# Residuals and half turns on TensorE, layernorm's Newton step on VectorE, later steps of a batch on another PSUM bank

### What does this kernel compute?

```python
h = _L0_tok_ref(x, ...)                       # conv1d, 64 -> 128 channels, 9 taps, bias; (8, 256, 128)
h = h + _L0_attn_ref(_layernorm(h), ...)
h = h + _L0_ffn_ref(_layernorm(h), ...)       # mean over tokens -> softmax -> best of 16 experts
h = h + _L1_attn_ref(_layernorm(h), ...)      # softmax attention, 8 heads of 64
h = h + _L1_ffn_ref(_layernorm(h), ...)       # two of 8 experts

def _layernorm(x, eps=1e-05):
    m, v = mean(x), var(x)
    return (x - m) / sqrt(v + eps)

def _fourier_attention(x, w_qkv, w_proj, b_proj, paramR):     # 8 heads of 16
    diff = q[:, :, :, None, :] - k[:, :, None, :, :]
    near0 = abs(diff) < 1e-08
    safe = where(near0, 1.0, diff)
    s = where(near0, R, sin(R * safe) / safe)
    a4 = prod(s, axis=-1) ** 4
    attn = a4 / (sum(a4, axis=-1) + 1e-06)
    out = einsum('bhqk,bhkd->bhqd', attn, v)
    return out @ w_proj.T + b_proj
```

### What was edited?

The residuals of the pieces were subtractions on GpSimd in SBUF (`first_left`, `third_piece`); now TensorE sums identity times the argument and minus identity times the pieces so far in bank 7 (`rest`), and ScalarE casts the second and the third piece from there (`next_piece`). The reduction by half turns was one VectorE operation in SBUF; now TensorE makes it in bank 7 with a diagonal of -pi (`reduce_args`), and VectorE clips from PSUM. Of the layernorms "in" and "ffn" GpSimd keeps the addition of eps and the power (`inverse_std`); five operations of the Newton step and the scale go to VectorE in three parts. A batch's projection, gate and expert write to bank 6 instead of bank 7; both their halves stand at one place, and the expert's steps come later. The two diagonals for the new matmuls (-pi and -1) are made by ScalarE at the start.

```diff
@@ GpSimd
-            def first_left(b, s):
-                pool.wait_ge(piece_made[s][0], b + 1)
-                nc.gpsimd.tensor_tensor(left[s][:, :, :], arg[s][:, :, :], piece[s][0][:, :, :], ALU.subtract).then_inc(left_made[s], 1)
-            def third_piece(b, s):
...
-                nc.gpsimd.tensor_tensor(piece[s][2][:, :, :], left[s][:, :, :], piece[s][1][:, :, :],
-                                        ALU.subtract).then_inc(piece_made[s][2], 1)
+            def inverse_std(k, b):
...
+                nc.gpsimd.tensor_tensor(lnw[k][:, 0, :], agg[k][:, :, 1], eps_col[:, :], ALU.add).then_inc(s, 1)
+                pool.wait_ge(s, 6 * b + 1)
+                nc.gpsimd.tensor_tensor(lnw[k][:, 1, :], lnw[k][:, 0, :], pow_col[:, :], ALU.pow).then_inc(s, 1)
@@ def side(u):
-                    if step == 4:
-                        layer_scale("in", ahead)
-                    if step == 11:
-                        first_left(ahead, 1)
-                    if step == 13:
-                        third_piece(ahead, 1)
-                        first_left(ahead, 0)
-                    if step == 15:
-                        third_piece(ahead, 0)
+                if 0 < ahead < B and step == 3:
+                    inverse_std("in", ahead)
...
-                    if step == 10:
-                        layer_scale("ffn", behind)
+                if 0 <= behind < B and step == 10:
+                    inverse_std("ffn", behind)
@@ ScalarE
-            def second_piece(b, s):
-                act.wait_ge(left_made[s], b + 1)
-                wait(act, piece_out[s][1], 32 * b)
-                nc.scalar.copy(piece[s][1][:, :, :], left[s][:, :, :]).then_inc(piece_made[s][1], 1)
+            def next_piece(b, s, p):
+                act.wait_ge(rest_made[s], 2 * b + p)
+                wait(act, piece_out[s][p], 32 * b)
+                nc.scalar.copy(piece[s][p][:, :, :], bank[SIDE].rearrange("p (s t) -> p s t", s=2)).then_inc(piece_made[s][p], 1)
@@ def side(u, place):
-                    if at == (12, 3):
-                        second_piece(ahead, 1)
-                    if at == (12, 4):
+                    if at in ((11, 3), (12, 3)):
+                        next_piece(ahead, 1, at[0] - 10)
+                    if at == (14, 1):
                         first_piece(ahead, 0)
-                    if at == (14, 1):
-                        second_piece(ahead, 0)
+                    if at in ((15, 1), (15, 4)):
+                        next_piece(ahead, 0, 1 + at[1] // 4)
@@ VectorE
-            def reduce_args(b):
-                dve.wait_ge(whole, b + 1)
-                wait(dve, left_made[0], b)
-                nc.vector.scalar_tensor_tensor(arg[0][:, :, :], turns[:, :, :], -PI, arg[1][:, :, :],
-                                               ALU.mult, ALU.add).then_inc(arg_step, 1)
+            def layer_scale(k, b, part):
+                w, m = lnw[k], agg[k][:, :, 0]
+                ve, y, t, t2, nmr, r, t3 = (w[:, i, :] for i in range(7))
+                q, n = ln_step[k], 6 * b
+                if part == 0:
...
+                    nc.vector.tensor_tensor(t, ve, y, ALU.mult).then_inc(q, 1)
+                    dve.wait_ge(q, n + 3)
+                    nc.vector.tensor_tensor(t2, t, y, ALU.mult).then_inc(q, 1)
+                elif part == 1:
+                    dve.wait_ge(q, n + 4)
+                    nc.vector.tensor_scalar(t3, t2, -0.5, 1.5, ALU.mult, ALU.add).then_inc(q, 1)
+                    dve.wait_ge(q, n + 5)
+                    nc.vector.tensor_tensor(r, t3, y, ALU.mult).then_inc(q, 1)
+                else:
+                    dve.wait_ge(q, n + 6)
+                    nc.vector.scalar_tensor_tensor(nmr, m, -1.0, r, ALU.mult, ALU.mult).then_inc(ln_ready[k], 1)
             def clip_args(b):
-                dve.wait_ge(arg_step, b + 1)
-                nc.vector.tensor_scalar(arg[0][:, :, :], arg[0][:, :, :], HALF_PI, -HALF_PI, ALU.min, ALU.max).then_inc(arg_made[0], 1)
+                dve.wait_ge(args_reduced, b + 1)
+                wait(dve, rest_made[0], 2 * b)
+                nc.vector.tensor_scalar(arg[0][:, :, :], bank[SIDE].rearrange("p (s t) -> p s t", s=2), HALF_PI, -HALF_PI,
+                                        ALU.min, ALU.max).then_inc(arg_made[0], 1)
@@ def side(u, place):
-                    if at == (12, 1):
-                        reduce_args(ahead)
-                    if at == (12, 2):
+                    if at[0] == 4 and place < 4:
+                        layer_scale("in", ahead, place - 1)
+                    if at == (13, 3):
                         clip_args(ahead)
...
+                    if at[0] == 11 and place < 4:
+                        layer_scale("ffn", behind, place - 1)
@@ TensorE
+            def reduce_args(b, part):
...
+                o = bank[SIDE][:, part * L:(part + 1) * L]
+                nc.tensor.matmul(o, ident[:, :], arg[1][:, part, :], start=True, stop=False)
+                mm = nc.tensor.matmul(o, half_turn[:, :], turns[:, part, :], start=False, stop=True)
...
+            def rest(b, s, p):
...
+                nc.tensor.matmul(o, ident[:, :], arg[s][:, :, :].rearrange("p s t -> p (s t)"), start=True, stop=False)
+                for n in range(p + 1):
+                    mm = nc.tensor.matmul(o, minus_one[:, :], piece[s][n][:, :, :].rearrange("p s t -> p (s t)"),
+                                          start=False, stop=(n == p))
+                mm.then_inc(rest_made[s], 1)
@@ def side(u, place):
+                    if at in ((11, 1), (12, 1)):
+                        rest(ahead, 1, at[0] - 11)
+                    if at[0] == 13:
+                        reduce_args(ahead, place - 1)
+                    if at == (14, 2):
+                        rest(ahead, 0, 0)
+                    if at == (15, 2):
+                        rest(ahead, 0, 1)
...
-                    if at[0] == 8:
-                        project_o(behind, place - 1)
+                    if at == (8, 2):
+                        for part in range(2):
+                            project_o(behind, part)
...
-                    if at[0] == 1:
-                        expert(behind - 1, place - 1)
+                    if at == (3, 2):
+                        for part in range(2):
+                            expert(behind - 1, part)
@@ before the units
             project_v(0)
-            pe.wait_ge(v_taken, 2)
+            for p in range(2):
+                rest(0, 1, p)
+            for part in range(2):
+                reduce_args(0, part)
+            pe.wait_ge(arg_made[0], 1)
+            for p in range(2):
+                rest(0, 0, p)
@@ def attend(i, t):
-                    if i % H in (1, 4) and i >= H:
-                        pe.wait_ge(nrm_t_made["o" if i % H == 1 else "ffn"], i // H)
+                    if i % H in (1, 2, 4, 5, 7) and i >= H:
+                        pe.wait_ge({1: nrm_t_made["o"], 2: attn_added, 4: nrm_t_made["ffn"], 5: lg_made, 7: ffn_added}[i % H],
+                                   i // H)
```

More of the change, by code:

```diff
@@ L121, in build @@
         magic_col = sb("magic_col", [P, 2])
+        half_turn = sb("half_turn", [P, P])
+        minus_one = sb("minus_one", [P, P], BF16)
         prep = sb("prep", [P, 8, L])
         arg = [prep[:, 2 * s:2 * s + 2, :] for s in range(2)]
-        left = [prep[:, 4 + 2 * s:6 + 2 * s, :] for s in range(2)]
         turns = sb("turns", [P, 2, L])
@@ L193, in build @@
         qk_done = sem("qk_done"); v_done = sem("v_done"); v_taken = sem("v_taken")
-        arg_made = [sem(f"arg_made{s}") for s in range(2)]; arg_step = sem("arg_step")
+        arg_made = [sem(f"arg_made{s}") for s in range(2)]; args_reduced = sem("args_reduced")
+        diag_set = sem("diag_set"); rest_made = [sem(f"rest_made{s}") for s in range(2)]
         turned = sem("turned"); whole = sem("whole")
         piece_made = [[sem(f"piece_made{s}_{p}") for p in range(NPIECE)] for s in range(2)]
-        left_made = [sem(f"left_made{s}") for s in range(2)]
         piece_out = [[sem(f"piece_out{s}_{p}") for p in range(NPIECE)] for s in range(2)]
@@ L220, in build @@
         l_done = sem("l_done"); l_taken = sem("l_taken"); r_iota = sem("r_iota"); r_chain = sem("r_chain")
-        r_ready = sem("r_ready"); r_exp = sem("r_exp"); w_set = sem("w_set")
+        r_ready = sem("r_ready"); r_exp = sem("r_exp");
         wp_ready = sem("wp_ready"); wp_turned = sem("wp_turned"); wp_copied = sem("wp_copied"); b2_added = sem("b2_added")
@@ L229, in wait @@
                 eng.wait_ge(s, value)
-        def late_ps(b):
-            return bank[SIDE if b < B - 1 else ATTEND]
         nW = [0, 0, 0]
@@ L315, in _ @@
             for b in range(B):
-                for s, p in ((1, 0), (1, 1), (0, 0), (1, 2), (0, 1), (0, 2)):
+                for s, p in ((1, 0), (1, 1), (1, 2), (0, 0), (0, 1), (0, 2)):
                     store_piece(b, s, p)
-                for s, p in ((1, 0), (0, 0), (1, 1), (1, 2), (0, 1), (0, 2)):
```

(132 more changed lines are left out.)

11 lines of the change are left out of this document (5 added, 6 removed).

### Where does the old version spend its time?

How to read it: one execution, slowest core, us unless ns; L and a number is a source line. 1 busy time by engine, 2 the same in 40 slices (tenths; PEclk the granted TensorE clock), 3 DMA queues, 4 the chain that set the end, 5 groups by cost and what they waited for, 6 DMA issues and landing times.

```text
span 1491.7 us, 17307 instructions
## 1 busy us (share of the span) xinstructions
PE 1072.2 (72%) x4820; PEld 516.8 (35%) x4820; DVE 1209.6 (81%) x1560; ACT 1004.6 (67%) x1499; POOL 1140.9 (76%) x925
## 2 busy tenths in 40 slices
PE   4565766666676667676767676666677699999998
PEld 3112322222232223222322232212222466666666
DVE  0799999989988998899889998998999556564343
ACT  2676777777777777787777777777767566554332
POOL 3399899998998899899989998999979946542000
PEclk9999999999999999999999999999999899999999
DMA  2400000000000000000000000000000000000000
GB/s 69 100 8 25 11 6 20 15 9 7 23 14 8 7 24 12 8 6 21 12 8 12 18 13 6 13 18 9 7 5 1 2 1 3 1 1 1 8 8 15
DMA packets 29077, 20.79 MB, mean 14 GB/s; under 512 B 6572, under 2 KB 25622, under 8 KB 28982
## 3 DMA queue, kind: packets, MB, share of 16 engines
q1 hardware_dynamic: 28406, 19.43, 4.8%
q10 hardware_dynamic: 576, 0.26, 0.1%
HBM read 12.33 MB, written 7.34 MB: 13 GB/s over the span
## 4 chain that ended last, share of the span: by engine, by line
PE 39%; DVE 27%; issue 20%; ACT 7%; POOL 6%; SPq 1%; DVEq 0%; DMA 0%; POOLq 0%; ACTq 0%
DVE num L949 17%; PE pair L1332 11%; DVE rec_pair L963 6%; PE pair L1494 4%; PE pair L1482 4%; PE pair L1344 4%; PE pair L1174 3%; ACT den L647 2%; DVE den L956 2%; PE pair L1304 2%; PE pair L1429 2%; PE pair L1388 2%; PE pair L1402 2%; ACT pair L660 2%; POOL eight L441 1%
## 5 line engine op out<-in xcount | busy, mean ns | idle before, releaser
L1332 PE MATMUL pair<-q_op,k_op 10*128 10x512 bf16 x2048 | 532.5, 603 | 381.7 <-DVE num L949 306.5
L956 DVE SCALAR_TENSOR_TENSOR den<-pair,den 128x1024 f32<-128x1024 f32 x384 | 461.2, 1216 | 59.3 <-PE pair L1332 56.6
L660 ACT ACTIVATE pair<-pair 128x1024 f32<-128x1024 f32 x384 | 381.9, 1006 | 143.2 <-PE pair L1332 142.1
L949 DVE SCALAR_TENSOR_TENSOR num<-pair,num 128x1024 f32<-128x1024 f32 x384 | 443.0, 1198 | 27.0 <-ACT pair L660 27.0
L1332 PEld LDWEIGHTS pair<-q_op,k_op 10*128 10x128 bf16 x2048 | 96.7, 100 | 742.6 <-DVE num L949 422.2
L647 ACT ACTIVATE den<-pair 128x1024 f32<-128x1024 f32 x128 | 131.1, 1024 | 125.0 <-PE pair L1332 125.0
L441 POOL TENSOR_TENSOR eight<-eight 128x1024 f32<-128x1024 f32 x64 | 150.3, 2349 | 68.7 <-ACT eight L666 68.5
L419 POOL TENSOR_TENSOR head<-eight 128x512 f32<-128x512 f32 x128 | 162.9, 1273 | 10.0
L419 POOL TENSOR_TENSOR eight<-den 128x1024 f32<-128x1024 f32 x64 | 150.9, 2358 | 9.4 <-DVE den L956 9.4
L419 POOL TENSOR_TENSOR eight<-num 128x1024 f32<-128x1024 f32 x64 | 154.4, 2412 | 1.8 <-DVE num L949 1.8
L450 POOL TENSOR_TENSOR eight<-eight 128x1024 f32<-128x1024 f32 x64 | 150.7, 2355 | 0.0
(11 more groups left out here) (203 smaller groups left out, 1475.7 us busy)
## 6 DMA issues: line engine op xcount, KB each, us to landing
k_op<-k_pieces SPq DMA_DIRECT2D x256, 12.0 KB
q_op<-q_pieces SPq DMA_DIRECT2D x256, 12.0 KB
q_pieces<-piece SPq DMA_DIRECT2D x48, 64.0 KB, 1.5
k_pieces<-piece SPq DMA_DIRECT2D x48, 64.0 KB, 1.6
xs<-in_x SPq DMA_DIRECT2D x16, 64.0 KB, 2.6
w_sb<-in_w SPq DMA_DIRECT2D x1, 1024.0 KB
out<-h SPq DMA_DIRECT2D x4, 256.0 KB, 2.3
q_op<-in_q_rows SPq DMA_DIRECT2D x16, 40.0 KB
```

The costliest lines, as they stand in the source:

```text
L660: nc.scalar.activation(a[:, :], a[:, :], ACT.Sin).then_inc(act_done[c], 1)
L949: nc.vector.scalar_tensor_tensor(n, pair[PAIR[c]][:, :], scale, n, ALU.mult, ALU.mult).then_inc(taken[c], 1)
L956: nc.vector.scalar_tensor_tensor(d, pair[PAIR[c]][:, :], 1.0, d, ALU.mult, ALU.mult).then_inc(taken[c], 1)
L1332: mm = nc.tensor.matmul(a[:, t * 512:(t + 1) * 512], k_op[j][r:r + ROWS, lane, par * P:(par + 1) * P], q_op[j][r:r + ROWS, :, lane, :], st ...
```

### What were the times without the change?

| what | before |
|---|---|
| median of 3 runs | 1490.39 us (1489.42 to 1491.78) |
| profiled execution, its time | 1493.49 us |
| its span | 1491.7 us |
| VectorE (DVE) busy | 1209.6 us (81%) |
| GpSimd (POOL) busy | 1140.9 us (76%) |
| TensorE (PE) busy | 1072.2 us (72%) |
| ScalarE (ACT) busy | 1004.6 us (67%) |
| DVE busy in 436 to 572 us | 127.12 us of 136 |
| POOL busy in 436 to 572 us | 123.65 us of 136 |
| PE and ACT busy in 436 to 572 us | 90.22 and 103.01 us of 136 |

### Did it help?

Change in run time: +6.2%.

The changed kernel takes 1582.39 us (median of 4 runs, 1581.97 to 1583.57) against 1489.91 us before: slower, ratio 1.062 (95% interval 1.0601 to 1.0638), 92.5 us more.

A forecast was written before the change was run, and what follows sets the result against it. The prediction took VectorE to bound the kernel where the change acts. Its terms, -29 + 80 + 14 + 10 = +75 us, less 25 us for overlap, gave +50 us: 1540 us, range 1496 to 1575 us.

The forecast's parts named there:

- VectorE as the bound: Where the change acts, VectorE bounds the kernel: multiplications and reciprocals leave little room, 34.8 us idle before den rows in 800 us.
- GpSimd's relief: GpSimd's subtractions for the residuals leave it, but off the path; no gain was counted for this.
- The prologue: Before the first fill, the pieces become one serial chain of fp32 passes and copies: about 10 us added on the path.
- The TensorE term: In the loop, about 11 us a batch of fp32 passes in blocks near 2 us: perhaps 2 us a batch, 14 us added.
- The gain of 29 us: On VectorE, the reduction goes and one clip from PSUM stays: about 4.1 us a batch saved, 29 us in seven batches.
- The Newton mechanism: Ten SBUF-to-SBUF VectorE operations a batch stand behind GpSimd: 0.8 us for a first, 1.5 for a follower, 80 us for fifteen layernorms.
- The 25 us for overlap: Taken off the sum of added and removed time, because VectorE's standing lets TensorE's fills catch up.

### Why was the prediction wrong?

It forecast slower, 1540 us with a range up to 1575; the kernel took 1582.4 us, 92.5 us more than before instead of 50. The sum was 29 us gained, 80 + 14 + 10 us lost, 25 us off for overlap. The main cause is the residuals and half turns on TensorE: matmuls that stand in its order between the fills, which write the next PSUM pair for VectorE and ScalarE. With every other operation in place and only these new matmuls thinned to 16 columns, the kernel gave back 53.6 us, 8.8 of them before the first fill.

Taken back one after the other, three moved parts make up the loss: the residuals and half turns 48.0 us (1582.4 to 1534.4), then the Newton step 26.3 us (to 1508.1), then the later steps and the other bank 16.0 us (to 1492.1, the kernel before in that measurement). In the other order the Newton step gives 37.4 us and the residuals and half turns 36.8. So inside the loop of units the two returns are worth about the same; the 11.6 us by which the first fill comes earlier go with the residuals and half turns.

- **VectorE as the bound was right.** It stayed the busiest engine in the units, 127.32 of 146 us. GpSimd's relief shows no gain; its wait for ScalarE grew from 68.7 to 137.4 us.
- **The prologue was right.** The pieces of the first batch became a serial chain; 10 us were forecast, and the first fill came at 50.56 instead of 39.91 us.
- **The TensorE term was mis-sized, 14 us for the loop: the step that failed most.** About 11 us a batch of fp32 passes in blocks near 2 us, delaying fills by 2 us a batch, were forecast. The trace has 16.2 us a batch, 3.4 of them bf16 passes that the forecast left out, and a block of 3 us among them (2.05 us for the fp32 pass over 512 columns, 1.06 us for two bf16 passes), behind which VectorE was idle for 3.02 us. Thinned to 5.5 us a batch, they shorten the loop from 152.76 to 146.42 us a batch, 44 us in seven batches, with the thin matmuls still in the way. The forecast took the blocks for mostly hidden without asking, for each place, which fill stands right behind it: at place 1 it is the one that VectorE needs next.
- **The gain of 29 us, for the reduction and the slow clip leaving VectorE, was mis-sized too.** The two did shrink, from 4.7 to 0.68 us of VectorE a batch. But with the thinned matmuls units 10 to 13 of a batch took 35.50 us, with the slow operations and no new matmuls 36.36 us: 0.9 us a batch, not 4.1 (the thin matmuls still hold something up, so this is a lower bound of the gain). One place in the trace before suggests why: the reduction stood in part in time in which the projection and the attention's matmuls held up the next fill anyway. No run shows it.
- **The Newton mechanism was right, its size too large.** The forecast was 5.5 us a layernorm, 80 us in all, because operations on two elements with SBUF on both sides would wait for GpSimd's running instruction. They do, up to 2.27 us for one. Layernorm "in" took 5.1 us, "ffn" only 2.2 us: its second operation meets a GpSimd instruction of 0.72 us, that of "in" one of 2.34 us. Nor does every follower wait: the fourth operation starts just before GpSimd's next one and takes 0.16 us. Taken back alone the Newton step saves 37.4 us, after the residuals and half turns 26.3 us, not 80. The Trainium skill's page "SBUF — State Buffer", section "SBUF: two separate sides", says that GpSimd and a VectorE operation with two SBUF inputs or in a two-port mode exclude each other for a whole instruction; the trace agrees, 967.11 + 2.27 us against GpSimd's 967.02 + 2.34.
- **The 25 us for overlap had the wrong sign.** They were taken off because VectorE's standing would let the fills catch up. But the Newton step alone costs 26.3 us and the residuals and half turns alone 36.8 us, and both together 74.3 us, 11.1 us more than the sum. The stalls fall mostly into different units of a batch; where they meet, in units 14 and 15, taking back either one saves most of what both save (1.27 and 1.52 of 1.62 us a batch).
- **The later steps had no term.** With both computations taken back the kernel is still 16.0 us over before. The trace puts most of it on 1.4 us a batch in units 14 and 15, where GpSimd waits 15.9 us in eight batches (1.9 us before) for moments that come later, and VectorE's reciprocal then waits for GpSimd; and on 1.0 us a batch in units 3 to 7, where gate and expert moved. No run moved these steps back one by one, so this split is read, not shown by experiment.

The clock is no cause, though the profile suggests it: the granted clock reads 1.00 in the units before and 0.50 after. The fills, the same instructions, took 603 ns before and 600 ns after, and 603 ns with the residuals and half turns taken back, where the reading is 0.998.

```profile
L1332 PE MATMUL pair<-q_op,k_op 10*128 10x512 bf16 x2048 | 532.5, 603 | 381.7 <-DVE num L949 306.5
L1359 PE MATMUL pair<-q_op,k_op 10*128 10x512 bf16 x2048 | 497.7, 600 | 389.0 <-DVE num L951 300.8
```

### What carries over to other kernels?

An engine that looks 66% busy is not free for extra work when its instructions alternate with a bottleneck engine's: price a block by the instruction that stands right behind it in its queue, and put it where the next consumer is furthest away. Work that looks slow on the bottleneck engine may stand in time in which that engine would wait anyway; look at what the others do in those microseconds before counting its removal as a gain. And a chain of tiny VectorE operations in SBUF beside a busy GpSimd can cost up to a whole GpSimd instruction for each operation, however small it is (2.27 us here for one that took 0.16 us in the prologue, beside an idle GpSimd).

### What did the runs show of the hardware?

The clock's record cannot be taken at its word before its first change. In the changed kernel's prologue, all under a reading of 1.00, the same fp32 pass over 512 columns took 2.07 us at 24.69 us and 1.10 us at 36.77 us, behind the residual and half-turn passes between; at 38.76 us it took 1.87 us again, and from 40 us the reading is 0.50. So TensorE ran at 1.2 GHz at 24.69 us, at 2.4 GHz for a short while around 37 us, and at 1.2 GHz in the units. The fills, 603 ns before and 600 ns after, say that it ran at 1.2 GHz in the units of the kernel before too, where the reading stays 1.00 until about 1180 us. The Trainium skill's page "TensorE: Matmul & The Clock Gate", section "What's actually happening", says that the throttled state is the default and that activity releases it; these durations agree. The section "Seeing it yourself" warns that the clock's trace events have been seen to be unreliable on this chip; here the durations of one instruction settled it.
